# Layer 3 of a four-layer graph network: half-height matmuls for the third slot group, and a product moved from GpSimd to VectorE

**Trace summary.** One profiled execution on the slowest core, in us unless ns is written; L12 is line 12 of the kernel. 1 busy time (PEld: TensorE's weight loads), 2 busy tenths in 40 slices (PEclk: granted clock), 3 DMA queues, 4 the chain that ended last, 5 costly groups with the idle time before them and its releaser, 6 DMA issues.

```text
span 697.3 us, 15068 instructions
## 1 busy us (share of the span) xinstructions
PE 582.2 (83%) x5740; PEld 542.4 (78%) x5740; DVE 507.3 (73%) x921; ACT 251.4 (36%) x397; POOL 201.1 (29%) x144
## 2 busy tenths in 40 slices
PE   0788589999903996898885699999999999999797
PEld 0677589999802653697873599999999999999797
DVE  3753498888295466265857689999999999999711
ACT  2699011111103223565551143333333333333363
POOL 1119000000020012253512044444444444444541
PEclk9995699999755999898998699999999999999999
DMA  8693111111000000000000000000000000000001
GB/s 282 270 374 137 37 47 47 42 35 45 0 1 0 1 1 0 0 2 0 2 0 4 1 2 2 2 0 0 0 0 0 0 0 0 0 0 2 0 17 45
DMA packets 8355, 24.37 MB, mean 35 GB/s; under 512 B 688, under 2 KB 3696, under 8 KB 6256
## 3 DMA queue, kind: packets, MB, share of 16 engines
q1 hardware_dynamic: 7328, 23.10, 9.1%
q10 hardware_dynamic: 976, 0.59, 0.6%
HBM read 22.61 MB, written 1.08 MB: 34 GB/s over the span
## 4 chain that ended last, share of the span: by engine, by line
PE 27%; DVE 24%; issue 16%; DVEq 1%; ACT 1%; POOL 1%; ACTq 0%; POOLq 0%
PE bank L1085 10%; PE bank L1226 7%; PE bank L1063 6%; DVE denc L1722 5%; DVE tc L1740 4%; DVE yc L1747 4%; DVE h L1338 2%; PE bank L1236 2%; DVE G L1607 2%; PE bank L1115 1%; DVE stats L1292 1%; PE bank L1207 1%; DVE e L1630 1%; POOL rstd L526 1%; DVE mv L1295 0%
## 5 line engine op out<-in xcount | busy, mean ns | idle before, releaser
L1226 PE MATMUL bank<-ATc,denc 128*128 128x128 f32 x1536 | 185.7, 279 | 15.2 <-ACT ATc L857 8.4
L1226 PEld LDWEIGHTS bank<-ATc,denc 128*128 128x128 f32 x1536 | 179.2, 194 | 17.2 <-issue 16.6
L600 POOL TENSOR_TENSOR dTc<-dTc,yc 128x512 f32<-128x512 f32 x64 | 112.9, 1764 | 163.7 <-ACT yc L851 111.8
L1085 PE MATMUL bank<-pcs,Ar 128*128 128x256 f32 x768 | 94.4, 286 | 7.2 <-DVEq L1324 3.7
L1085 PEld LDWEIGHTS bank<-pcs,Ar 128*128 128x128 f32 x768 | 93.2, 195 | 8.6 <-DVEq L1324 4.5
L849 ACT ACTIVATE yc<-bank 128x512 f32<-128x512 f32 x64 | 38.2, 597 | 164.0 <-PE bank L1226 164.0
L1722 DVE TENSOR_SCALAR denc<-cB,rc 128x2048 f32<-128x2048 f32 x48 | 84.9, 1773 | 0.3 <-DVE rc L1714 0.3
L458 POOL TENSOR_TENSOR rstd<-var,power 128x4 f32<-128x4 f32 x12 | 12.2, 1013 | 208.3 <-DVE var L1297 208.3
L1023 PE MATMUL bank<-whp,G 128*128 128x136 bf16 x768 | 63.8, 227 | 8.9 <-DVE G L1516 8.9
L1236 PE MATMUL bank<-XW,yc 128*128 128x128 f32 x512 | 67.5, 275 | 1.8 <-DVE yc L1747 1.8
L1063 PE MATMUL bank<-pcs,A 128*128 128x385 bf16 x256 | 44.4, 335 | 28.7 <-DVEq L1317 28.7
(11 more groups left out here) (194 smaller groups left out, 731.9 us busy)
## 6 DMA issues: line engine op xcount, KB each, us to landing
a<-in_adj SPq DMA_DIRECT2D x16, 1024.0 KB, 6.1
rows<-tau SPq DMA_DIRECT2D x16, 256.0 KB, 3.1
out<-X SPq DMA_DIRECT2D x4, 256.0 KB, 2.2
W<-in_L_gnn_W ACTq DMA_DIRECT2D x1, 192.0 KB, 7.0
attB<-in_L_gnn_att_weight ACTq DMA_DIRECT2D x1, 128.0 KB, 5.9
a3B<-in_L_gnn_a ACTq DMA_DIRECT2D x1, 128.0 KB, 8.6
W<-in_L_gnn_weight ACTq DMA_DIRECT2D x1, 64.0 KB, 1.9
W<-in_L_gnn_W ACTq DMA_DIRECT2D x1, 64.0 KB, 7.6
```

What stands on the lines that cost most here:

```text
L600: nc.gpsimd.tensor_tensor(own, own, yc[b][c][:, :], ALU.mult).then_inc(yd_ready, 1)
L1085: last = nc.tensor.matmul(bank[t % 2][:, 0:2 * D], Ar[t % 4][:, kt, :], pieces[:, kt, :], start=kt == 0, stop=kt == T - 1)
L1226: last = nc.tensor.matmul(bank[c][:, P * k:P * k + P], denc[b][:, part, j0:j0 + P], ATc3[b][:, part, :], start=part == 0, stop=part == NC - 1)
```

**Timings so far.**

| | us |
|---|---|
| runs of the kernel before | 699.16, 700.52, 700.79; median 700.52 |
| the profiled execution | 699.03 |
| its span, first to last instruction | 697.3 |
| PE busy, over the span | 582.2 (83%) |
| DVE busy | 507.3 (73%) |
| ACT busy | 251.4 (36%) |
| POOL busy | 201.1 (29%) |
| L1226, the matmuls of `num3` | 185.7 |
| L1722, the three `denc` a tile | 84.9 |
| L1747, `refine` | 64.5 |
| L600, POOL's product | 112.9 |

**Reference program.**

```python
XW = h @ W                                   # h = relu(layernorm(x))
s_col = XW @ a[0, :f];  s_row = XW @ a[0, f:]
Z1 = leaky_relu(s_row[:, None] + s_col[None, :], 0.01)
den = exp(Z1)                                # 2048 x 2048
num = A @ den
att = where(num != 0, den / where(num != 0, num, 1.0), 0.0)
H = A @ (att @ XW)
```

**Patch.** The groups become column tiles 0 to 5, 6 to 12 and 13 to 15 (`CHUNKS`), so that the third holds few slots (at most 53 in a tile for this input, against at most 105 and 115 in the others). Its slot numbers get 64 added (`halfb`), and they are compared with 65 to 128, twice, so that each slot of the third group stands in rows 0 to 63 and again in rows 64 to 127. `denw`, 128 x 1024, then holds `den` of the third group for all 2048 columns: rows 0 to 63 for the columns of banks 0 and 2, rows 64 to 127 for those of banks 1 and 3; `qBw` is `qB3` laid out in the same way, by four more activations on ACT. `num3` handles two banks at a time: first the 16 matmuls of the two full groups, then 8 matmuls of half height (64 rows), one on the upper and one on the lower rows in turn. `times_own` moves from POOL to DVE, behind `times_y` of the same bank.

```diff
-CHUNKS = ((0, 5), (5, 10), (10, 16))
+CHUNKS = ((0, 6), (6, 13), (13, 16))
+HP = P // 2
+JW = CHUNKS[2][0]
...
-        denc = [at(f"denc_{b}", 24 * b, [P, NC, N]) for b in range(2)]
+        denc = [at(f"denc_{b}", 24 * b, [P, NC - 1, N]) for b in range(2)]
+        denw = [at(f"denw_{b}", 24 * b + 16, [P, HALF]) for b in range(2)]
+        qBw = at("qBw", 199, [P, HALF])
...
             def by_slots3():
-                sweep(pool, tile3)
                 pool.wait_ge(num3_bank, 4 * (T - 1) + 8)
...
                 js = slice(q * BANK, q * BANK + BANK)
+                half, k = HP * (q % 2), BANK * (q // 2)
+                nc.scalar.activation(qBw[half:half + HP, k:k + BANK], bank[5][half:half + HP, :], ACT.Exp, scale=0.99)
                 nc.scalar.activation(qB3[:, js], bank[5][:, :], ACT.Exp, scale=0.99).then_inc(qt_ready, 1)
...
+            nc.tensor.matmul(ranks[:, :, JW:T], onesb[:, :], halfb[:, :].unsqueeze(2).to_broadcast([P, T, T - JW]),
+                             start=False, stop=False)
...
-            def num3(it, b, c):
+            def num3(it, b, p):
+
 
                 pe.wait_ge(denc_ready, 3 * it + 3)
                 pe.wait_ge(at3_ready, it + 3)
-                pe.wait_ge(t_ready, 4 * it + c + 1)
+                for c in (2 * p, 2 * p + 1):
+                    pe.wait_ge(t_ready, 4 * it + c + 1)
+                    for k in range(4):
+                        j0 = P * (4 * c + k)
+                        for part in range(NC - 1):
+                            nc.tensor.matmul(bank[c][:, P * k:P * k + P], denc[b][:, part, j0:j0 + P],
+                                             ATc3[b][:, part, :], start=k == 0 and part == 0, stop=False,
+                                             skip_group_check=True)
                 for k in range(4):
-                    j0 = P * (4 * c + k)
-                    for part in range(NC):
-                        last = nc.tensor.matmul(bank[c][:, P * k:P * k + P], denc[b][:, part, j0:j0 + P],
-                                                ATc3[b][:, part, :], start=part == 0, stop=part == NC - 1)
-                last.then_inc(num3_bank, 1)
+                    j0 = BANK * p + P * k
+                    for c in (2 * p, 2 * p + 1):
+                        rows = slice(HP * (c % 2), HP * (c % 2) + HP)
+                        last = nc.tensor.matmul(bank[c][:, P * k:P * k + P], denw[b][rows, j0:j0 + P],
+                                                ATc3[b][rows, NC - 1, :], start=False, stop=k == 3, skip_group_check=True)
+                        if k == 3:
+                            last.then_inc(num3_bank, 1)
...
-                for c in range(4):
-                    num3(it, b, c)
+                for p in range(2):
+                    num3(it, b, p)
                     if within(it, -1):
-                        u3(it - 1, 1 - b, c)
+                        u3(it - 1, 1 - b, 2 * p)
+                        u3(it - 1, 1 - b, 2 * p + 1)
...
-                nc.vector.tensor_tensor(G3[b][:, :, :], iota[:, :].unsqueeze(1).to_broadcast([P, T, P]),
-                                        slotb[:, bass.ds(it, 1), :].rearrange("p o j -> p (o j)").unsqueeze(2)
-                                        .to_broadcast([P, T, P]), ALU.is_equal).then_inc(g3_ready, 1)
+                nc.vector.tensor_tensor(G3[b][:, 0:JW, :], iota[:, :].unsqueeze(1).to_broadcast([P, JW, P]),
+                                        slotb[:, bass.ds(it, 1), 0:JW].rearrange("p o j -> p (o j)").unsqueeze(2)
+                                        .to_broadcast([P, JW, P]), ALU.is_equal).then_inc(g3_ready, 1)
...
+                nc.vector.tensor_tensor(G3[b][:, JW:T, :].rearrange("p j (h s) -> p j h s", h=2),
+                                        iota[:, HP:P].unsqueeze(1).unsqueeze(1).to_broadcast([P, T - JW, 2, HP]),
+                                        slotb[:, bass.ds(it, 1), JW:T].rearrange("p o j -> p (o j)").unsqueeze(2)
+                                        .unsqueeze(3).to_broadcast([P, T - JW, 2, HP]), ALU.is_equal).then_inc(g3_ready, 1)
...
+                den, row = (denc[b][:, c, :], qB3) if c < NC - 1 else (denw[b][:, :], qBw)
+                nc.vector.tensor_scalar(den, row[:, :], rc[b][:, c, 0:1], rc[b][:, c, 1:2],
                                         ALU.mult, ALU.max).then_inc(denc_ready, 1)
...
+            def times_own(it, b, c):
+
+                dve.wait_ge(own3_ready, it + 1)
+                dve.wait_ge(y_ready, 4 * it + c + 1)
+                own = dTc[b][:, 4 * c:4 * c + 4, :].rearrange("p j i -> p (j i)")
+                nc.vector.tensor_tensor(own, own, yc[b][c][:, :], ALU.mult).then_inc(yd_ready, 1)
...
                     times_y(it, b, c)
+                    times_own(it, b, c)
```

More of the change, by code:

```diff
@@ L157, in gnn_stack @@
         Eb = at("Eb", 176, [P, T, P], BF16)
-        x3 = at("x3", 202.75, [P, T, 3])
-        e3 = at("e3", 203, [P, T, 3])
+        x3 = at("x3", 203, [P, T, 3])
+        e3 = at("e3", 203.1875, [P, T, 3])
         ul3 = e3[:, :, 0:2]
         t3 = e3[:, :, 2]
[L162 to L167, removed]
+        cr2 = at("cr2", 203.375, [P, T, 2])
+        q3 = at("q3", 203.5, [P, T])
+        um3 = at("um3", 203.5625, [P, T])
+        rp = at("rp", 203.625, [P, T, 2, 3], BF16)
+        last3 = at("last3", 203.8125, [P, NC, 2])
+        rest2 = at("rest2", 203.84375, [P, T, 2])
         ATc3 = [at(f"ATc3_{b}", 196 + 1.5 * b, [P, NC, P]) for b in range(2)]
@@ L188, in gnn_stack @@
         iota = const("iota", [P, P], BF16)
+        halfb = const("halfb", [P, 1], BF16)
         rc = [const(f"rc_{b}", [P, NC, 2]) for b in range(2)]
@@ L447, in _ @@
             nc.gpsimd.memset(onesb[:, :], 1.0).then_inc(const_ready, 1)
-            pool.wait_ge(const_ready, 5)
+            nc.gpsimd.memset(halfb[:, :], 0.5).then_inc(const_ready, 1)
+            pool.wait_ge(const_ready, 6)
             nc.gpsimd.affine_select(out=ident[:, :], in_=ones[:, :], compare_op=ALU.is_equal, fill=0.0, base=0,
                                     pattern=[[-1, P]], channel_multiplier=1).then_inc(const_ready, 1)
-            pool.wait_ge(const_ready, 6)
+            pool.wait_ge(const_ready, 7)
             nc.gpsimd.tensor_copy(identb[:, :], ident[:, :]).then_inc(const_ready, 1)
@@ L1199, in gather3 @@
             def gather3(it, b):
-                pe.wait_ge(g3_ready, it + 1)
+                pe.wait_ge(g3_ready, 2 * it + 2)
                 pe.wait_ge(e3_copied, it + 1)
@@ L1606, in one_hot3 @@
                     apart(dve)
-                nc.vector.tensor_tensor(G3[b][:, :, :], iota[:, :].unsqueeze(1).to_broadcast([P, T, P]),
-                                        slotb[:, bass.ds(it, 1), :].rearrange("p o j -> p (o j)").unsqueeze(2)
-                                        .to_broadcast([P, T, P]), ALU.is_equal).then_inc(g3_ready, 1)
+                nc.vector.tensor_tensor(G3[b][:, 0:JW, :], iota[:, :].unsqueeze(1).to_broadcast([P, JW, P]),
+                                        slotb[:, bass.ds(it, 1), 0:JW].rearrange("p o j -> p (o j)").unsqueeze(2)
+                                        .to_broadcast([P, JW, P]), ALU.is_equal).then_inc(g3_ready, 1)
+                if not isinstance(it, int):
+                    apart(dve)
+                nc.vector.tensor_tensor(G3[b][:, JW:T, :].rearrange("p j (h s) -> p j h s", h=2),
+                                        iota[:, HP:P].unsqueeze(1).unsqueeze(1).to_broadcast([P, T - JW, 2, HP]),
+                                        slotb[:, bass.ds(it, 1), JW:T].rearrange("p o j -> p (o j)").unsqueeze(2)
+                                        .unsqueeze(3).to_broadcast([P, T - JW, 2, HP]), ALU.is_equal).then_inc(g3_ready, 1)
             one_hot3(0, 0)
@@ L1721, in den3 @@
                 dve.wait_ge(num3_bank, 4 * it + 4)
-                nc.vector.tensor_scalar(denc[b][:, c, :], qB3[:, :], rc[b][:, c, 0:1], rc[b][:, c, 1:2],
+                den, row = (denc[b][:, c, :], qB3) if c < NC - 1 else (denw[b][:, :], qBw)
+                nc.vector.tensor_scalar(den, row[:, :], rc[b][:, c, 0:1], rc[b][:, c, 1:2],
                                         ALU.mult, ALU.max).then_inc(denc_ready, 1)
```

2 lines of the change are left out of this document (1 added, 1 removed).

**Predicted.** DVE was taken as the bound, PE close behind. Its terms gave -0.72 us a tile, -8.6 over twelve tiles; with start and tail 10.7, rounded to 11: profiled 688.0, median 689.5 us, range 685.5 to 700.

**Effect.** New time over old: 0.9879, so faster.

The changed kernel takes 691.19 us (median of four runs, 690.29 to 691.85) against 699.84 for the kernel before on the same chip: ratio 0.9879, interval 0.9849 to 0.9909, 8.65 us less. The forecast was 689.5 with a range of 685.5 to 700 and 11 us less. A second measurement beside other kernels gave 691.5 against 700.15, ratio 0.9896 (0.9847 to 0.9945). The profiled execution has a span of 688.5 us and a time of 690.29.

What follows compares the result with a forecast made beforehand.

Steps and rivals of the forecast that it cites:

- DVE is the bound: Layer 3's sweep: DVE sets the pace, before and after; PE's wait ahead of num3 becomes about 1.3 us.
- POOL holds DVE up by 2.68 us a tile, and all of it goes: Sweep loop: removing POOL's product frees DVE of the whole delay, -2.68 us a tile.
- Costs on DVE: Per tile: halved third denc -0.56 us, four products +2.44, one-hot in two pieces +0.08; tile 15.85.
- The halves work side by side: PE in num3: 16 half-height matmuls take 1.79 us a tile, not 3.57; PE needs 14.5; chance 0.6.
- Rival 1: PE's half-height matmuls run one after the other, changes of height cheap: 691.5 to 699 us; chance 0.23.
- rival 2: Halves serial and each change of height drains PE, 0.27 us each: 707 us; chance 0.12 shared with another rival.
- Start of the sweep: From the first denc to G of tile 1: 0.4 us less, tile 1 beginning near 415.8.
- Tail: From G of tile 13 to the last refine: 1.7 us less, with POOL's casts costing DVE +1.6.
- nothing up to the product: From the last refine to the product that follows: no change, 0 us.
- Ahead of the sweep: Everything up to the first denc: no change, 0 us; extra activations in layer 2's end cost nothing.
- The sum: Whole kernel: sweep ends 10.7 us earlier, rounded to 11; profiled time 688.0, median 689.5 us.
- The parts are independent: Sweep loop: the parts' effects on DVE simply add, to -0.72 us a tile.

Runs made afterwards that it cites:

- experiment 1: Kernel before with only the product moved from POOL to DVE: 699.62 us against 701.45, ratio 0.9985.
- experiment 4: Changed kernel plus 64 POOL products into a scratch buffer nobody reads: 751.92 us against 701.45 for the kernel before, ratio 1.0744.
- the sorted one: Changed kernel with each eight half-height matmuls ordered four on lower rows, then four on upper: 689.49 us against 701.45 for the kernel before, ratio 0.9852.
- experiment 6: Changed kernel with banks one at a time, half-height matmuls on the same 64 rows: 716.37 us against 699.45 before; with the product on POOL, 717.27.

**Why the prediction was right, point by point.**

- **DVE is the bound.** Right. DVE stays 97% busy in the loop, and PE's idle time ahead of num3 went from 0.70 to 0.96 (forecast 1.3).
- **POOL holds DVE up by 2.68 us a tile, and all of it goes.** Right (2.72 over the twelve tiles): 1.34 for each denc, 0.68 for each refine. Shown by taking POOL's product away (experiment 1) and by adding one that serves nothing (4).
- **Costs on DVE.** Product 0.60 from start to start (0.61 forecast), denw 0.72 (0.70), one-hot in two pieces 2.27 (2.28). The tile is 15.82 (15.85). The loop gained 9.66 and not 8.6, for two reasons: I took 16.57 for all tiles of before from one tile, where the mean over twelve was 16.63 (0.7 us), and the tile of after is 0.03 shorter (0.3).
- **The halves work side by side.** Right, 1.09 us for 16 passes (1.11 forecast: 0.89 and two changes). But a change of height costs PE 0.19 us and not 0.11: a part of it falls on the full passes ahead and behind, outside the 1.09. Four a tile are 0.3 more, which makes PE's need 14.9 and not 14.5, and its idle time 0.96 and not 1.3.
- **Rival 1, serial halves at PE's old pace, 691.5 to 697.5.** It rested on changes of 0 to 0.11 us. With the 0.19 measured (estimate) PE would need 15.87 + 4 x 0.19 = 16.6 us a tile in that case, the 16.63 of before, and the time would be near 700. So the condition of rival 2, changes over 0.17 us, is met, and it falls by its other half alone: the halves aren't serial. No kernel here has four changes and wholly serial halves; the sorted one, with three passes of 16 still side by side, is full on PE at 15.90.
- **Start of the sweep, -0.4.** It was -2.40: PE had its full clock earlier behind its start than in the profile of before (granted 0.61 over 394 to 400 us and 1.00 over the next six, against 0.50 and 0.95). With 24.6 in the second profile it is -0.9. This term can't be read off one profile.
- **Tail, -1.7, and nothing up to the product.** Here the size was off, on the side that made the forecast too low. POOL's casts were expected at 640 us, behind all of num3; the wait that is left on POOL counts to the end of tile 14, with its credit of 8, so they came at 625.94 and delayed PE's last tile as well. And the stretch to the product grew by 1.7, of which the half clock behind the last refine is about 1.4 (4.80 against 3.42 in the second profile).
- **Ahead of the sweep, 0.** +1.75 in the profiled pair, by the clock in layer 2.
- **The sum.** From the first denc to the product the profiles differ by 10.6 us, and the forecast had 10.7. That is luck: the loop and the start gave 3.1 us more than forecast, the tail and the stretch to the product 3.2 less. So is the end of the last refine at 648.03 where the forecast had 648, since the first denc was 1.75 late. The profiled time fell by 8.7 us and not by 10.7 for that clock ahead of the sweep.
- **The parts are independent.** The forecast added them up on DVE. The sum holds only with both in place: the move alone gains 4.1 us in the loop, the halving alone loses 1.7, both together gain 9.66. With the product on DVE the halving gives 5.5 us (195.40 to 189.87), as added up. With full height, the order of the banks that the pairs need costs 1.8 us in the loop beside POOL's product and nothing without it.

**What to carry to other kernels.**

When a vector instruction of one shape shows two or three durations, look at what GpSimd does beside it: its product cost VectorE 0.7 us each here, more than the 0.60 that VectorE needs to make it itself. Use half-height matmuls only in pairs on the two halves of the rows, in turn, and in long stretches: alone they go at the pace of full ones, and each change of height costs 0.19 us, so that eight passes between two changes are dearer than eight full ones. When work leaves an engine's list, look up what stands behind it there: it starts earlier and may hit the critical path.

**What the runs showed of the hardware.**

- fp32 passes of 128 columns: 0.112 us at full height and at half height on the same rows (experiment 6); with upper and lower rows in turn 0.112 for two (the changed kernel). A change between 128 and 64 rows costs 0.19 us, half of it ahead and half behind (1.53 us for eight, experiment 6). The Trainium skill (TensorEngine Tiling (Array Packing), Key Properties) says that different tiles can load and multiply in parallel and that a change of tiling mode drains TensorE. The trace agrees with the first by two passes in 0.112 us, and the 0.19 us of each change fits the second.
- Four POOL products of 128 x 512 that no other engine waits for cost DVE 3.5 us a tile, 0.88 each (experiment 4); in the kernel before POOL's own products cost 2.7.
- PE fell to half clock in the sweep's last stretch in some profiles of the same kernel (3.45 us for 16 passes in the first of the changed kernel) and not in others (2.05 in the second); over all kernels the stretch from the last refine to the product took 3.1 to 5.2 us.
